# Graph network kernel: three one-hot building steps per edge group instead of two, a third one-hot buffer, and source one-hots by pointer comparisons

### What is the reference?

```python
h = relu(layernorm(x))
theta = h[dst] - h[src]
w = sigmoid(relu(theta @ W1 + b1) @ W2 + b2)                  # a gate for each edge
x = x + segment_sum(w * theta, dst) + indeg * (h @ W4 + b4)
h = relu(layernorm(x))
# twice (a relu after the first): h = layernorm(gcn(h))
norm = dinv[src] * ew * dinv[dst]                              # self loops are added
gcn(h) = segment_sum((h @ W)[src] * norm, dst) + b
x = x + h
```

### Which lines change?

The program gets three building steps for each group (one in the first half, two in the second) and three one-hot buffers instead of two in the gated pass. With that 510 steps lie in the gated pass, 20 in the tail and 78 in the first convolution; 33 tiles of S instead of 22 are finished before the convolutions. In the first convolution 18 instead of 63 of the batches of gathered rows are placed beside building steps. TensorE does the products of a building step ahead of the edge rows of the next group instead of after them, and ScalarE's evictions stand at other places in its order. In the gated pass the source one-hots are made by four `tensor_scalar` comparisons with a pointer operand instead of one `tensor_tensor` with broadcast operands; the tail and the first convolution keep the old form. The third buffer shares its memory with W14 and six vectors, which are loaded once more after the last step of the tail.

```diff
-RING0 = 2
+RING0 = 3
-BUILD = (1, 1)
+BUILD = (1, 2)
...
-IN_A = 7 * BATCHES
+IN_A = 2 * BATCHES
...
+        early_a.append(spare[:, 0:PPS * P].rearrange("p (q a) -> p q a", q=PPS))
+        early_k.append(spare[:, PPS * P:PPS * (P + KEYS)].rearrange("p (q k) -> p q k", q=PPS))
...
+                sp.wait_ge(sel_used, S1)
+                for n, name in LATE_VEC:
+                    sp.dma_start(vec[n][:, :], c[name].partition_broadcast(P)).then_inc(ld_const, 16)
...
-                        for at in STEP_AT.get((g, h), ()):
+                        for at in STEP_AT.get((g + h, 1 - h), ()):
                             build_act(at)
...
                         if h == 1:
                             carry_over(g)
+                        for at in STEP_AT.get((g, h), ()):
+                            build_pe(at)
                         if g + 1 < NG:
                             apart(g + 1, h)
-                        for at in STEP_AT.get((g, h), ()):
-                            build_pe(at)
...
-                dve.tensor_tensor(sel_a, iota_row[:, :].unsqueeze(1).broadcast_to([P, PPS, P]),
-                                  f[:, 0, first:first + PPS].unsqueeze(2).broadcast_to([P, PPS, P]), ALU.is_equal)
+                if at >= S0:
+                    dve.tensor_tensor(sel_a, iota_row[:, :].unsqueeze(1).broadcast_to([P, PPS, P]),
+                                      f[:, 0, first:first + PPS].unsqueeze(2).broadcast_to([P, PPS, P]), ALU.is_equal)
                 for q in range(PPS):
                     e = first + q
+                    if at < S0:
+                        dve.tensor_scalar(sel_a[:, q, :], iota_row[:, :], f[:, 0, e:e + 1], None, ALU.is_equal)
...
+                    if now == CHAIN[1][0]:
+                        dve.wait_ge(ld_const, 16 * 18)
```

More of the change, by code:

```diff
@@ L249, in build_program @@
         neg = sb("neg", [P, P])
-        W14 = sb("W14", [P, 2 * F])
+        spare = sb("spare", [P, 8 * F])
+        W14 = spare[:, 6 * F:8 * F]
         WG = [sb("WG1", [P, F]), sb("WG2", [P, F])]
-        vec = {n: sb("v_" + n, [P, F]) for n in ("b1", "w2", "b4", "c1", "gm1", "bt1", "c2", "gm2", "bt2")}
+        vec = {n: sb("v_" + n, [P, F]) for n in ("b1", "w2", "b4")}
+        LATE_VEC = (("c1", "L1_gnn_b1"), ("gm1", "L1_gnn_gamma1"), ("bt1", "L1_gnn_beta1"),
+                    ("c2", "L1_gnn_b2"), ("gm2", "L1_gnn_gamma2"), ("bt2", "L1_gnn_beta2"))
+        vec.update({n: spare[:, i * F:(i + 1) * F] for i, (n, _) in enumerate(LATE_VEC)})
         b2col = sb("b2col", [P, 1])
```

### What does the profiler show before the change?

How to read it: one execution, slowest core, us unless ns; L and a number is a source line. 1 busy time by engine, 2 the same in 40 slices (tenths; PEclk the granted TensorE clock), 3 DMA queues, 4 the chain that set the end, 5 groups by cost and what they waited for, 6 DMA issues and landing times.

```text
span 3690.8 us, 78073 instructions
## 1 busy us (share of the span) xinstructions
PE 3006.1 (81%) x26341; PEld 2919.7 (79%) x26341; DVE 2452.5 (66%) x11219; ACT 1200.0 (33%) x3417; POOL 2452.6 (66%) x2461
## 2 busy tenths in 40 slices
PE   3566677777777777777777777999999999999998
PEld 3466677777776777777777777899888999999998
DVE  4444577777777777777777777999998333344443
ACT  3233444445444444444444444222222000000000
POOL 1577777777777777777777773655554453577775
PEclk8788889899999899998999897999999999999999
DMA  5566656666676666666666664434344777777786
GB/s 151 158 156 163 161 157 191 188 198 199 194 196 200 187 193 189 193 192 187 199 195 198 197 201 122 144 135 143 111 145 151 283 294 286 265 294 289 285 305 218
DMA packets 416377, 730.39 MB, mean 198 GB/s; under 512 B 157969, under 2 KB 295521, under 8 KB 407895
## 3 DMA queue, kind: packets, MB, share of 16 engines
q1 hardware_dynamic: 280604, 443.33, 35.5%
q0 software_dynamic: 104128, 267.61, 26.3%
q10 hardware_dynamic: 31248, 14.48, 1.5%
HBM read 566.75 MB, written 178.24 MB: 202 GB/s over the span
## 4 chain that ended last, share of the span: by engine, by line
POOL 28%; PE 22%; DVE 17%; issue 13%; DMA 11%; ACT 6%; SPq 3%; ACTq 0%; POOLq 0%; DVEq 0%
POOL rows L842 18%; PE psA L1301 10%; POOL V L865 10%; DMA rows<-table,idx 5%; DVE psE L1648 4%; DVE rows L1774 4%; DMA A<-sums 3%; ACT V L1001 2%; PE psO L1273 2%; PE psN L1273 2%; PE psE L1212 2%; PE psE L1317 2%; DVE rows L1770 2%; DVE oh L1638 2%; PE psA L1225 1%
## 5 line engine op out<-in xcount | busy, mean ns | idle before, releaser
L842 POOL DMA_INDIRECT rows<-table,idx x1616 | 1610.2, 996 | 497.9 <-issue 471.3
L865 POOL DMA_INDIRECT V<-table,relr x792 | 799.4, 1009 | 480.1 <-issue 220.8
L1212 PE MATMUL psE<-rows,neg 128*128 128x128 f32 x3232 | 492.8, 299 | 297.1 <-DMA rows<-table,idx 296.7
L1212 PEld LDWEIGHTS psE<-rows,neg 128*128 128x128 f32 x3232 | 423.9, 205 | 328.9 <-DMA rows<-table,idx 328.2
L1225 PE MATMUL psA<-V,oh 128*128 128x131 f32 x3232 | 497.2, 302 | 68.8 <-ACT V L1001 68.7
L1001 ACT ACTIVATE V<-rows,V 128x128 f32<-128x128 f32 x1616 | 516.9, 390 | 13.1
L1225 PEld LDWEIGHTS psA<-V,oh 128*128 128x128 f32 x3232 | 451.9, 213 | 77.7 <-issue 45.7
L1648 DVE SCALAR_TENSOR_TENSOR psE<-psE,v_w 128x128 f32<-128x128 f32 x1616 | 419.6, 320 | 103.3 <-PE psE L1212 101.5
L996 ACT ACTIVATE V<-z,b2col 128x4 f32<-128x4 f32 x404 | 121.8, 301 | 1036.5 <-DVE psE L1648 1025.2
L1208 PE MATMUL psE<-pwin,ohT 128*128 128x128 bf16 x4848 | 363.7, 229 | 15.7 <-DMA pwin<-pwin_d 15.7
L1208 PEld LDWEIGHTS psE<-pwin,ohT 128*128 128x128 bf16 x4848 | 332.0, 104 | 24.9 <-issue 15.9
(11 more groups left out here) (190 smaller groups left out, 4788.3 us busy)
## 6 DMA issues: line engine op xcount, KB each, us to landing
A<-s_d SPq DMA_DIRECT2D x30, 3136.0 KB
H<-s_d SPq DMA_DIRECT2D x30, 3136.0 KB
relr<-relr_d SPq DMA_DIRECT2D x202, 256.0 KB
s_d<-A SPq DMA_DIRECT2D x57, 768.0 KB
s_d<-H SPq DMA_DIRECT2D x57, 768.0 KB
rows<-table,idx POOLq DMA_INDIRECT x1616
pwin<-pwin_d SPq DMA_DIRECT2D x202, 96.0 KB
s_d<-A SPq DMA_DIRECT2D x19, 832.0 KB
```

Source lines behind the costliest of these rows:

```text
L842: pool.indirect_dma_start(out=rows[u][:, j, :], out_offset=None, in_=tables[0], in_offset=bass.IndirectOffsetOnAxis(ap=idx[b][:, h * KU + ...
L865: pool.indirect_dma_start(out=g_slot[u][:, j, :], out_offset=None, in_=tables[n], in_offset=bass.IndirectOffsetOnAxis(ap=e_src[tile_no % 2 ...
L1212: done = pe.matmul(psE[h][:, j, :], neg[:, :], rows[u][:, j, 0:F], start=False, stop=(j == KU - 1))
```

### How fast was the old version?

| | |
|---|---|
| median of three runs | 3691.51 us |
| profiled execution, its own time | 3692.8 us |
| span in its profile | 3690.8 us |
| TensorE busy | 3006.1 us (81%) |
| VectorE busy | 2452.5 us (66%) |
| ScalarE busy | 1200.0 us (33%) |
| GpSimd busy | 2452.6 us (66%) |
| GpSimd gathers of the gated pass (L842), 1616 | 1610.2 us, and 497.9 us idle before them, 471.3 us of it "issue" |

### Did it help?

The kernel now needs 1.8% less time.

The kernel takes 3624.44 us (median of four runs, 3621.29 to 3627.48), against 3690.95 us before (four runs): a ratio of 0.982, 95% interval 0.9803 to 0.9837, or 66.5 us less. The profiled execution spans 3623.4 us.

A forecast was written before the change was run, and what follows sets the result against it. GpSimd's gathers were taken to pace the gated pass, VectorE and TensorE to be nearly full in the first convolution's building stretch. The sum was 3691 - 200 + 100, about 3595 us, range 3535 to 3665 us.

The forecast's parts named there:

- The gain of 200 us: First convolution: 170 steps at 2.16 us remove 367 us; products that stay bring back 165 us; net about 200 us.
- VectorE's work: Gated pass: three steps cost 5.77 us where two cost 3.52, so VectorE needs 10.2 us of a group.
- The loss in the gated pass: Gated pass: a group takes 11.1 us, 0.6 more over 170 groups, about 100 us lost.
- some 2 to 4 us of that wait: Gated pass: of VectorE's 6.6 us wait for the sums in every fourth group, 2 to 4 us stay.
- The reason given for slower gathers: Gated pass: gathers take 1.105 us beside a nearly full VectorE against 1.00, up to 0.8 us over eight.
- its cost on VectorE: Gated pass: with pointer comparisons instead of the broadcast form, a step rises from 1.76 to 1.92 us.
- The order of building products: Gated pass, slower case only: building products ahead of the edge rows in TensorE's order help lengthen a group to 11.9 us.
- The strongest way to a slower kernel: Gated pass: full wait, slower gathers and building products first make a group 11.9 us, kernel 3730 us; chance of slower 0.07.
- the full wait of 1.7 us: Gated pass, slower case: VectorE keeps its full 1.7 us of waiting a group on top of its work.

### Why was the prediction right, and where its terms missed?

The main cause is the moved work. The change puts 170 building steps of the first convolution, where VectorE and TensorE were both nearly full, into the gated pass, where GpSimd's gathers set the pace and VectorE was idle for about 2.5 us of each group. From the last group's gathers to the end the kernel now takes 1241.2 us instead of 1447.1, 205.9 us less; the gated pass takes 138.5 us more. With everything else of the change and two steps a group the kernel took 3664.85 us, so the third step is worth some 46 us net and the other parts 20 us: the pointer comparisons, the new order on TensorE and ScalarE and the third buffer, which were not separated there. The forecast was a fall of about 96 us, and 66.5 us came.

**The gain of 200 us was right.** It was worked out as 170 steps at 2.16 us, less the matrix products that had run beside them and stay, at the rate of the kernel's last stretch. Both terms held: the steps' stretch in the first convolution got 373.5 us shorter, where 367 us were forecast, 161.9 us came back behind it, where 165 us were forecast, and the rate was 0.118 us an instruction before and after.

**VectorE's work came out right by two errors that cancel.** 10.2 us of a group was forecast from the busy times of the comparisons, and 10.18 us was measured. But the sum of busy times counts overlaps between neighbouring instructions twice. A step with pointer comparisons takes 1.79 us and not 1.92, one with the broadcast comparison 1.57 us and not 1.76. The rest of VectorE's work in a group is 4.8 us, before and after, and not the 4.4 us that the forecast had left for it. That this work alone would fit beside the gathers was right too: with VectorE coming later to the sums, the group took 10.32 us, less than the 10.58 us before the change.

**The loss in the gated pass was too small: about 100 us forecast, 138.5 us measured.** The forecast took a group from 10.5 to 11.1 us; it went from 10.58 to 11.41 us. This term was mis-sized by 38.5 us. The forecast's own terms add up to 3591 us, given as 3595; with 38.5 us more lost and 6 us more won they come to the 3624 us measured. VectorE waits once in four groups for a tile of sums to be loaded from device memory, and some 2 to 4 us of that wait were expected to stay. What stayed is 43.6 us in eleven waits, 4.0 us each, just at the upper end, so 1.0 us a group. All of that is paid now: VectorE's 10.18 us, 1.0 us of this wait and 0.2 us of waits for TensorE's products make 11.4 us. Moving VectorE's node work two places back, which took 176.6 us of the wait away, made the kernel 182 us faster (3442.84 us; 173 us by the ratios to the kernel before). The same move in the kernel before took 230.3 us of the wait away and won 17 us; there VectorE waited for edge products and edge weights instead. So the third step turned a wait that cost nearly nothing into one that costs its full length. The Trainium skill ("Perfetto Trace Analysis", Optimization Strategy) says to look for the gaps on the engine that should be saturated and for what blocks it there. The traces agree: after the change VectorE's 194.6 us are that gap, and before the change, when GpSimd's gathers set the pace, closing 230.3 us of a larger gap on VectorE (296.1 us) was worth 17 us.

The 138.5 us also hold a gain that the forecast had put at nothing. Against the kernel with two steps and all else of the change, the third step cost 162.6 us in the pass; the other parts gave 24.1 us back there, so the third step alone was further from the 100 us forecast than the sum shows.

**The reason given for slower gathers was wrong.** The forecast read 1.105 us a gather beside a nearly full VectorE in the first convolution, and expected gathers of the gated pass to slow down as VectorE filled up, by up to 0.8 us a group. They became faster, 0.961 us where they had taken 0.996, though VectorE went from 7.9 to 10.2 us a group. With VectorE busy 98% of the time, after its node work was moved back, a gather still took 0.970 us. It is the form of the comparison that matters and not how busy VectorE is. Between 500 and 2200 us of the kernel before, the 256 gathers whose first 0.3 us overlapped a broadcast comparison took 1.13 us in the mean, against 0.946 us for the 271 that had no VectorE instruction beside their start; beside the pointer comparisons of the kernel after, 622 such gathers took 0.96 us. The 1.105 us of the first convolution come from the same thing: there, between 2350 and 2700 us of the kernel before, the 105 gathers that began beside a broadcast comparison took 1.21 us and the 72 others 0.95 us. With the broadcast form put back into the kernel with three steps, a gather took 1.041 us in the stretch from 1100 to 1600 us, against 0.962 us.

The Trainium skill ("SBUF — State Buffer", Who interferes with whom) states that a VectorE instruction with two inputs from SBUF contends with a GpSimd instruction that reads SBUF, and that `tensor_scalar` can contend too, in its two-port modes. Both inputs of the broadcast comparison lie in SBUF, and so do the indices of a gather: the first agrees with the 0.19 us that this comparison adds to a gather. Of the second the pointer comparisons, which are `tensor_scalar`, show hardly anything here, 0.02 us; in which mode they ran no run shows.

**The pointer comparisons were bought with the wrong engine's time.** They shorten the gathers of GpSimd, which was the limit with two steps, and load VectorE, which is the limit with three. With the broadcast form (one comparison of 128 x 512 in place of four of 128 x 128) left in the gated pass the kernel took 3586.13 us, 38 us less than the change as made (31 us by the ratios to the kernel before). The pass then lost 99 us instead of 138.5, so this form costs about as much as the forecast missed. The forecast counted its cost on VectorE at 0.16 us a step, where it is 0.22 us, and did not see what it gives the gathers.

**The order of building products** was not priced for the likely case and is worth nothing that could be measured with three steps: 3617.77 us with the old order, at the same ratio of 0.982. The strongest way to a slower kernel, 11.9 us a group with the full wait of 1.7 us, slower gathers and the new order in the way, did not come: the wait shrank as VectorE came later to it, and neither of the other two cost anything.

### What carries over to other kernels?

Moving work from a full stage into one with a spare engine pays in full until that engine becomes the limit. Then a wait in its instruction order that was harmless before can be added to its work, as the wait for the sums was here: look for the wait before moving the work, and place what waits later in the order. Price an instruction's form by the engine that sets the pace in that stage, and price it again when a change hands the pace to another engine. A slowdown seen beside a busy engine may belong to one form of instruction that overlaps it, so compare by overlapping instruction and not by busy share. Take the length of a repeated piece of work from the starts in the timeline, as busy times of neighbouring groups can count the same time twice.

### What did the runs show of the hardware?

- An indirect gather that began beside a broadcast `tensor_tensor` of 128 x 512 on VectorE (0.69 us) took 1.13 us in the mean, 0.19 us more than one that began beside nothing (256 and 271 gathers). Beside 128 x 128 comparisons with a pointer operand it was 0.02 us more (622 gathers).
- With three steps, VectorE's pauses went together with a lower TensorE clock. After 3.08 us of VectorE's waiting for the sums TensorE had stood idle 4.82 us, and its next eight products took 1.95 us instead of 1.07. Between 500 and 2200 us the kernel after had the lower level (1.2 GHz) granted for 283 us in all, and 20.5 us when VectorE came later to the sums; the granted clock in 1100 to 1600 us went from 0.92 to 0.99. In the kernel before, the same move left 205 us of 290 us at the lower level.
- Short VectorE instructions overlap their neighbours. Four pairs of comparisons (128 x 128 and 128 x 98, fp32) whose own durations are about 0.28 and 0.32 us take 1.79 us together, so 0.45 us a pair.
